# Scatter-add of gated expert rows into sums in DRAM, and the output projection inside the experts' block

### What is the reference?

```python
x = L0_attn_x
xn = _layernorm(x, axis=-1)
x = x + _L0_attn_ref(xn, ...) + _L0_ffn_ref(xn, ...)
...
def _L0_attn_ref(x, Wq, bq, Wk, bk, Wv, bv, Wo, bo, et_gate, is_gate, time_bias):
    ...
    context = jnp.matmul(attn, V)
    context = context.transpose(0, 2, 1, 3, 4).reshape(Bb, Tt, D)
    return context @ Wo.T + bo
...
def _L0_ffn_ref(x, w_router, w_gate, w_up, w_down):
    logits = jnp.einsum('th,eh->te', xf, w_router)
    probs = jax.nn.softmax(logits, axis=-1)
    topw, topi = jax.lax.top_k(probs, TOP_K)            # TOP_K = 2
    topw = topw / jnp.sum(topw, axis=-1, keepdims=True)
    onehot = (topi[..., None] == jnp.arange(E)).astype(x.dtype)
    combine = jnp.einsum('tk,tke->te', topw, onehot)
    gate = jax.nn.silu(jnp.einsum('th,eih->eti', xf, w_gate))
    up = jnp.einsum('th,eih->eti', xf, w_up)
    down = jnp.einsum('eti,ehi->eth', gate * up, w_down)
    out = jnp.einsum('eth,te->th', down, combine)
```

### What does the change do?

The gate of each row is stored beside its token number, and ScalarE multiplies the expert row by it when it copies it out of PSUM. GpSimd's indirect DMA no longer writes the row to a place of its own: it adds it to the token's row of sum_dram, a tensor in DRAM that GpSimd fills with x beforehand. Spare rows of a tile go to 128 rows behind the tokens. The combine phase is no longer a block of its own: its engine programs run at the end of the experts' block, its SBUF tensors lie where the weights of gate and up lay, its PSUM tensors are those of the experts. It loads the context (all of it, after the last tile's gate and up products), then the sums (after the last scatter), and adds the bias and the projection. The late weights are loaded by GpSimd's queue, ahead of its scatters, and are stored and loaded in rows of 1 KB. The last tile's copies are reordered a little.

```diff
...
 GUW = 2 * I
 GK = KT * GUW
 WSLOTS = 3
+PIECE = 256
 HALF_AT = NI * P - IC
 TBLEN = 448
 TBW = TBLEN + 2
...
             link(nc.vector.tensor_tensor(ssum[:], best[:, :, 0], best[:, :, 1], ALU.add))
             link(nc.vector.reciprocal(wsum[:], ssum[:]))
             for k in range(TOPK):
-                link(nc.vector.tensor_tensor(mem["gate_w"][:, k, :], best[:, :, k], wsum[:], ALU.mult))
+                link(nc.vector.tensor_tensor(mem["gates"][:, k, :, 1], best[:, :, k], wsum[:], ALU.mult))
 def positions(nc, mem, pool, chain):
...
     link(eng.tensor_copy(mem["tile_expert"][:], past[:, :, 0]))
     link(eng.tensor_scalar(past[:, :, 0], past[:, :, 0], float(1 - E // 2), 0.0, ALU.add, ALU.max))
     link(eng.tensor_scalar(past[:, :, 0], past[:, :, 0], 1.0, 16.0 * (E // 2), ALU.min, ALU.mult))
-    link(eng.tensor_scalar(past[:, :, 0], past[:, :, 0], 1.0, None, ALU.add))
+    link(eng.tensor_scalar(past[:, :, 0], past[:, :, 0], 16.0, None, ALU.add))
     link(eng.tensor_copy(mem["tile_loads"][:], past[:, :, 0]))
...
                 pool.wait_ge(sem["zeroed"], 16 * c + 16)
             pool.dma_start(mem["ids_dram"], io["spare_rows"]).then_inc(sem["ids_set"], 16)
+            pool.dma_start(mem["sum_dram"][NTOK:NTOK + P], mem["zero"][:, 0, :]).then_inc(sem["sums_set"], 16)
             positions(nc, mem, pool, sem["position_chain"])
             pool.wait_ge(sem["ids_set"], 16)
...
                         ap=mem["pos"][:, k, t:t + 1], axis=0), mem["xn"][:, t, :], None)\
                         .then_inc(sem["scattered"], 16)
                     pool.indirect_dma_start(mem["ids_dram"], bass.IndirectOffsetOnAxis(
-                        ap=mem["pos"][:, k, t:t + 1], axis=0), mem["token_rows"][:, k, t:t + 1], None)\
+                        ap=mem["pos"][:, k, t:t + 1], axis=0), mem["token_rows"][:, k, t, :], None)\
                         .then_inc(sem["ids_scattered"], 16)
             pool.wait_ge(sem["scattered"], 16 * TOPK * NT)
             pool.wait_ge(sem["ids_scattered"], 16 * TOPK * NT)
-            pool.dma_start(mem["row_of"][:], mem["ids_dram"][0:NTILE * P].rearrange("(t p) o -> p (t o)", p=P),
+            pool.dma_start(mem["row_of"][:], mem["ids_dram"][0:NTILE * P].rearrange("(t p) o -> p t o", p=P),
                            allow_slow_non_contiguous=True)\
-                .then_inc(sem["rows_loaded"], 16)
+                .then_inc(sem["w_late"], 16)
             for e in range(E):
                 owner, slot = (e + E // 2) % E, e % (E // 2)
...
                 nc.gpsimd.tensor_tensor(lo, raw, hi, ALU.subtract).then_inc(sem["gu_split"], 1)
                 pool.wait_ge(sem["gu_split"], 2 * e + 2)
                 if e < E // 2:
-                    pool.dma_start(mem["w_split"][slot], mem["w_all"][:, at:at + 2 * GK].bitcast(FP32)).then_inc(sem["w_stored"], 16)
+                    pool.dma_start(mem["w_split"][slot].rearrange("c p f -> p c f"), mem["w_all"][:, at:at + 2 * GK].bitcast(FP32)
+                                   .rearrange("p (c f) -> p c f", f=PIECE)).then_inc(sem["w_stored"], 16)
                     pool.wait_ge(sem["w_stored"], 16 * (slot + 1))
-            pool.wait_ge(sem["rows_loaded"], 16)
+            rows = lambda dram: dram[0:NTOK].rearrange("(n p) d -> p n d", p=P)
+            pool.dma_start(rows(mem["sum_dram"]), rows(io["x"])).then_inc(sem["sums_set"], 16)
+            pool.wait_ge(sem["w_late"], 16)
+            pool.wait_ge(sem["sums_set"], 32)
         def maxT_slot(u):
...
-def phase_experts(nc, io, mem, sem):
+def phase_experts(nc, io, mem, sem, out):
...
         xt = ps("xt", [P, HALF])
         ht = ps("ht", [P, 2, HALF // P, P])
         yp = ps("yp", [P, HALF])
+        tail = Combine(nc, io, mem, sem, out, ht, gu)
         block = ctx.enter_context(nc.Block())
         def down_over(engine, q):
...
                     sp.wait_ge(sem["xT_done"], t + 1)
                     load_tile(mem, sem, sp, t + 1)
                 load_down(t)
+            tail.sync(sp)
         @block.gpsimd
         def _(pool):
+            for e in range(E // 2, E):
+                pool.dma_start(w_all[:, e * 2 * GK:(e + 1) * 2 * GK].bitcast(FP32).rearrange("p (c f) -> p c f", f=PIECE),
+                              mem["w_split"][e - E // 2].rearrange("c p f -> p c f"))\
+                    .then_inc(sem["w_late"], 16)
             for t in range(NTILE):
                 pool.wait_ge(sem["y_ready"], t + 1)
-                pool.indirect_dma_start(mem["y_dram"], bass.IndirectOffsetOnAxis(
-                    ap=mem["row_of"][:, t:t + 1], axis=0), ys[:], None).then_inc(sem["y_stored"], 16)
+                if t:
+                    pool.wait_ge(sem["y_stored"], 16 * t)
+                pool.indirect_dma_start(mem["sum_dram"], bass.IndirectOffsetOnAxis(
+                    ap=mem["row_of"][:, t, 0:1], axis=0), ys[:], None, compute_op=ALU.add).then_inc(sem["y_stored"], 16)
+            tail.pool(pool)
         @block.tensor
         def _(pe):
...
             def gate_up(t):
                 e = pe.value_load(mem["tile_expert"][0:1, t:t + 1], min_val=0, max_val=E - 1)
-                loads = pe.value_load(mem["tile_loads"][0:1, t:t + 1], min_val=1, max_val=16 * E // 2 + 1)
+                loads = pe.value_load(mem["tile_loads"][0:1, t:t + 1], min_val=16, max_val=16 * (E // 2 + 1))
                 pe.wait_ge(sem["w_late"], loads)
                 pe.wait_ge(sem["x_lo"], t + 1)
                 for j in range(2):
...
                             n += 1
                     last.then_inc(sem["y_done" if part else "wd_used"], 1)
-            pe.sem_inc(sem["w_late"], 1)
             x_T(0)
             for t in range(NTILE):
                 if t:
...
                     down(t - 1)
             h_T(NTILE - 1)
             down(NTILE - 1)
+            tail.tensor(pe)
         @block.scalar
         def _(act):
...
                 if t:
                     act.wait_ge(sem["y_stored"], 16 * t)
-                nc.scalar.activation(ys[:], yp[:, 0:D], ACT.Copy).then_inc(sem["y_ready"], 1)
-            for e in range(E // 2, E):
-                act.dma_start(w_all[:, e * 2 * GK:(e + 1) * 2 * GK].bitcast(FP32), mem["w_split"][e - E // 2])\
-                    .then_inc(sem["w_late"], 16)
+                nc.scalar.activation(ys[:], yp[:, 0:D], ACT.Copy, scale=mem["row_of"][:, t, 1:2].bitcast(FP32))\
+                    .then_inc(sem["y_ready"], 1)
             copy_x(0)
             act.wait_ge(sem["pads_zeroed"], 1)
             for t in range(NTILE):
...
                     copy_x(t + 1)
                 if t:
                     copy_y(t - 1)
+            copy_w(NTILE - 1, 0)
             copy_h(NTILE - 1)
-            for part in range(2):
-                copy_w(NTILE - 1, part)
+            copy_w(NTILE - 1, 1)
             copy_y(NTILE - 1)
+            tail.scalar(act)
         @block.vector
         def _(dve):
...
                 hidden(t, 1)
                 if t + 1 < NTILE:
                     rest_x(t + 1)
+            rest_w(NTILE - 1, 0)
             rest_h(NTILE - 1)
-            for part in range(2):
-                rest_w(NTILE - 1, part)
-def phase_combine(nc, io, mem, sem, out):
...
+            rest_w(NTILE - 1, 1)
+            tail.vector(dve)
+class Combine:
+    def __init__(self, nc, io, mem, sem, out, ct, op):
+        self.nc, self.io, self.mem, self.sem = nc, io, mem, sem
+        self.ct = ct[:].rearrange("p s i q -> p s (i q)")[:, :, 0:KT * P].rearrange("p s (k q) -> p s k q", k=KT)
+        self.op = op
+        self.t = mem["tail"]
+        rows = lambda dram: dram[0:NTOK].rearrange("(n p) d -> p n d", p=P)
+        self.sum_rows, self.out_rows = rows(mem["sum_dram"]), rows(out)
+        self.ctx_rows = mem["ctx_dram"].rearrange("(s b g) h (r q) d -> g b s r h (q d)", s=2, b=2, q=HD)
+    def sync(self, sp):
+        sem, t = self.sem, self.t
+        sp.wait_ge(sem["gate_up"], 2 * NTILE)
+        sp.dma_start(t["wo"][:], self.io["w_o"]).then_inc(sem["wo_loaded"], 16)
+        for g in range(GU):
+            for b in range(2):
+                for s in range(2):
+                    sp.dma_start(t["cin"][64 * b:64 * b + 64, g, s], self.ctx_rows[g, b, s]).then_inc(sem["in_loaded"][g], 16)
+            if g == 0:
+                sp.dma_start(t["bo"][:], self.io["b_o"].partition_broadcast(P)).then_inc(sem["bo_loaded"], 16)
+        sp.wait_ge(sem["y_stored"], 16 * NTILE)
+        for q in range(NT // 4):
+            sp.dma_start(t["sums"][:, 4 * q:4 * q + 4, :], self.sum_rows[:, 4 * q:4 * q + 4, :])\
+                .then_inc(sem["sums_loaded"][q], 16)
+        for j in range(NT // 2):
+            sp.wait_ge(sem["res_ready"], j + 1)
+            sp.dma_start(self.out_rows[:, 2 * j:2 * j + 2, :], t["res"][:, 2 * j:2 * j + 2, :])\
+                .then_inc(sem["out_stored"], 16)
+        sp.wait_ge(sem["out_stored"], 16 * (NT // 2))
+    def pool(self, pool):
+        sem, t = self.sem, self.t
```

(93 more changed lines are left out.)

159 lines of the change are left out of this document (removed).

### What does the profiler show before the change?

How to read it: one execution, slowest core, us unless ns; L and a number is a source line. 1 busy time by engine, 2 the same in 40 slices (tenths; PEclk the granted TensorE clock), 3 DMA queues, 4 the chain that set the end, 5 groups by cost and what they waited for, 6 DMA issues and landing times. The chain is left out here.

```text
span 1587.1 us, 34417 instructions
## 1 busy us (share of the span) xinstructions
PE 1388.6 (87%) x12848; PEld 935.2 (59%) x12848; DVE 1130.2 (71%) x2645; ACT 876.5 (55%) x1252; POOL 444.7 (28%) x425
## 2 busy tenths in 40 slices
PE   1777469999999999999999996699999999999565
PEld 1665124444444444444444434699999999999554
DVE  2455879999899999999999910366666666666368
ACT  2223017777677777777777783355555555555211
POOL 7651316777642436000000000011111111111254
PEclk8888559999999999999999998899999999999767
DMA  3574552565566665333123005555444554455498
GB/s 107 182 214 148 120 160 63 85 101 95 96 102 207 168 194 118 49 49 46 28 30 48 9 7 211 211 156 160 151 153 149 160 158 150 150 155 160 117 261 227
DMA packets 192254, 204.60 MB, mean 129 GB/s; under 512 B 84942, under 2 KB 166400, under 8 KB 189922
## 3 DMA queue, kind: packets, MB, share of 16 engines
q1 hardware_dynamic: 175250, 131.36, 35.3%
q0 software_dynamic: 16128, 59.42, 11.9%
q10 hardware_dynamic: 720, 11.67, 1.8%
HBM read 137.98 MB, written 64.38 MB: 128 GB/s over the span
## 5 line engine op out<-in xcount | busy, mean ns | idle before, releaser
L932 ACT ACTIVATE probs<-sc 128x1024 f32<-128x1024 f32 x512 | 523.3, 1026 | 208.1 <-PE sc L848 152.8
L965 DVE CUSTOM_DVE_ANT_0 biased<-sm,bias_qk 128x512 bf16<-128x512 f32 x576 | 374.6, 689 | 35.0 <-PE sm L805 27.4
L1106 PE MATMUL gu<-w_all,x_hi 128*128 x1136 | 292.2, 330 | 3.2 <-DVE x_lo L1210 3.2
L1083 POOL DMA_INDIRECT y_dram<-ys,row_of x71 | 68.2, 960 | 786.0 <-ACT ys L1182 786.0
L805 PE MATMUL sm<-stack 62*128 62x512 f32 x1024 | 235.8, 456 | 39.0 <-DVE rowmax L968 18.7
L832 PE MATMUL sc<-stack 64*128 64x512 f32 x1024 | 258.2, 501 | 6.6 <-DMA stack<-maxT 6.6
L968 DVE TENSOR_REDUCE rowmax<-sm 128x1 f32<-128x512 f32 x384 | 247.5, 686 | 11.3 <-PE sm L805 5.2
L832 PEld LDWEIGHTS sc<-stack 64*128 64x128 f32 x1024 | 96.0, 184 | 214.0 <-issue 187.9
L1106 PEld LDWEIGHTS gu<-w_all,x_hi 128*128 128x128 f32 x1136 | 201.7, 190 | 3.8 <-issue 3.8
L1106 PE MATMUL gu<-w_all,x_lo 128*128 x568 | 184.1, 324 | 0.0
L1223 DVE TENSOR_TENSOR h_lo<-ht,h_hi 128x384 fp32r<-128x384 f32 x142 | 72.6, 552 | 155.3 <-ACT h_hi L1175 155.3
(11 more groups left out here) (171 smaller groups left out, 1900.6 us busy)
## 6 DMA issues: line engine op xcount, KB each, us to landing
wd_raw<-w_dn_in SPq DMA_DIRECT2D x142, 384.0 KB, 3.7
stack<-qk_dram SPq DMA_DIRECT2D x192, 128.0 KB
qk_dram<-w_gu SPq DMA_DIRECT2D x32, 512.0 KB, 2.9
w_raw<-w_gu_in POOLq DMA_DIRECT2D x8, 1408.0 KB, 8.0
w_split<-w_all POOLq DMA_DIRECT2D x4, 2816.0 KB, 11.2
w_all<-w_split ACTq DMA_DIRECT2D x4, 2816.0 KB, 20.3
xs_dram<-w_gu POOLq DMA_DIRECT2D x18, 512.0 KB, 3.3
xs<-xs_dram SPq DMA_DIRECT2D x71, 128.0 KB, 3.2
```

The costliest lines, as they stand in the source:

```text
L932: nc.scalar.activation(probs[:, step % 2, 2 * hp:2 * hp + 2, :], sc[:, 2 * hp:2 * hp + 2, :], ACT.Exp, scale=1.0 / SCALE_INV).then_inc(sem ...
L965: nc.vector.tensor_tensor_reduce(biased[:, slot], sm[:, slot, :], table, 1.0, LOWEST, ALU.add, ALU.max, to).then_inc(sem["ring_free"], 1)
L1106: last = nc.tensor.matmul(gu[:, 2 * j + which, 0:IC], x[:, k, :], w_all[:, bass.ds(e * (2 * GK) + at, IC)], start=(i == 0), stop=(i == 3 * ...
```

### How long did it take before?

| what | value |
| --- | --- |
| time, median of 3 runs | 1592.41 us (1592.33 to 1595.63) |
| the profiled execution's own time | 1589.89 us |
| its span in the profile | 1587.1 us |
| PE busy | 1388.6 us (87%) |
| DVE busy | 1130.2 us (71%) |
| ACT busy | 876.5 us (55%) |
| POOL busy | 444.7 us (28%) |
| DMA moved | 204.60 MB, mean 129 GB/s |
| w_all<-w_split, 4 loads of 2816.0 KB by ScalarE's queue | 20.3 us from issue to landing, median |
| wd_raw<-w_dn_in, 142 loads of 384.0 KB | 3.7 us from issue to landing, median |

### Faster or slower?

The edit saved 2.7% of the run time.

The changed kernel takes 1555.54 us (median of 4 runs, 1553.57 to 1560.07), the kernel before 1594.02 us in the same comparison. The ratio is 0.9732, with a 95% interval of 0.9689 to 0.9774: faster by 2.3 to 3.1%. The profiled execution took 1554.42 us, with a span of 1552.5 us, against 1587.1 us of before: 34.6 us less.

What follows compares the result with a forecast made beforehand. The prediction took the combine at the end as bound by its bytes, at 306 GB/s with full DMA engines. Its terms summed as 1592.4 - 36 + 3 + 1 = 1560 us, with a range of 1543 to 1600 us.

Steps and rivals of the forecast that it cites:

- bytes set the length of the tail: End of the kernel, the combine: 12 MB moved instead of 20 MB at the same rate, about 40 us; minus 36 us.
- two of five: End of the kernel, the combine: two of five VectorE steps go, as does the barrier; no separate size given.
- The last scatter was to land: End of the kernel: the sums can't come before the last scatter has landed, near 1496 us.
- TensorE's 32 tiles: End of the kernel, the combine: at that clock they need about as long as the 12 MB, about 40 us.
- the start of the experts: First two scatters: fairer sharing in 1 KB rows, but first scatter behind 11 MB in its queue; plus 3 us for worse rows.
- The fair sharing: Start of the experts: late weights in 1 KB rows share more fairly with the down weights they crowd out; no separate size.
- the scatters: The 71 scatters of the experts: an addition in DRAM takes 5.5 us, still hidden in 6.8 us, few late; plus 1 us.
- The strongest way to a slower kernel: Experts' scatters: additions land after 7.5 us or so, ScalarE waits every tile, about 1630 us; slower given 0.18.

### Why was the prediction right in its total, and wrong in its reason?

The forecast was 1560 us, 32 us less than before. The measured median is 1555.54 us against 1594.02 us, ratio 0.9732 (0.9689 to 0.9774). The total held; of its terms one had a mechanism that the runs don't bear out, one the wrong sign, and one stretch of the kernel was not in it.

**The main cause.** All of the gain, 40.2 us of the trace, is made behind the last scatter, where the time to the end fell from 95.5 to 55.3 us. Of the parts that were put back into the changed kernel, VectorE's gating steps cost most. Since ScalarE multiplies by the gate when it copies a row out of PSUM, and the DMA adds the rows, VectorE has three steps for a pair of token tiles instead of seven. With four such steps alone put back, this stretch took 78.9 us, 23.6 more, with VectorE busy for 10.00 of 10 us; with a separate block and 8 MB of loads put back as well, leaving the steps out took it from 92.3 to 74.6 us. About half of the 23.6 us is there because two such steps take 2.88 us beside GpSimd's additions and 0.87 us without them. The second part is the joined block: with the last stage in its own block the stretch took 70.8 us, 15.5 more, since the context was asked for 7 us after the last scatter and not 8 us before it, and the sums queued behind it. The 8 MB of loads alone cost 4.5 us.

With block, steps and bytes put back together it was 92.3 us, near the 95.5 us of the kernel before. That doesn't settle what held the kernel before, as the two tails are built differently: VectorE began on the sums 35.5 us after the last scatter there and took 3.4 us for a pair, where in the kernel before it began after 24.5 us and took 4.3 us. In the kernel before VectorE was busy for 40.4 of 50 us only, and the chain that ended last went round a loop of 13.6 us for three pairs: store, load of the next inputs into the freed buffer (5.5 us), transposes, projection, VectorE's sums. The change took this loop away together with the steps. No experiment put it back, so its share of the 40.2 us isn't known.

**The step that failed: bytes set the length of the tail.** The prediction read full DMA engines, 306 GB/s, as what held the stage, and took 12 MB instead of 20 MB at that rate as the saving. But with 8 MB of loads put back the stretch grew by just 4.5 us, with the DMA engines at 385 GB/s and a share of 1.09 and TensorE still busy for over 9 of 10 us. With the separate block and the 8 MB put back, so 20 MB behind a barrier as before, it took 74.6 us and not 95.5. Beside the block and the steps the 8 MB cost nothing (92.3 us with them, 93.5 us without). So neither is 306 GB/s a ceiling nor are 20 MB enough for 95.5 us. Whether the transfers' time held the kernel before in its loop of four buffers stays open. VectorE's steps were named, as two of five, without a price. They were four of seven, and 38.3 of VectorE's 59.7 us in that stage: with the bytes gone and the steps kept, VectorE's work alone would have been longer than the 40 us forecast for the bytes.

That the size came out near, -36 us forecast and -40.2 us measured, is in part luck, as two errors met. The last scatter was to land 4 us after its start and took 10.1 us beside the loads of the context. In the other direction, TensorE's 32 tiles were put at about 40 us at the clock of the kernel before; the granted clock rose to 1.00 from 0.74, and from the first pair's addition to the last VectorE took 34.1 us, in a chain of ScalarE, VectorE and TensorE of 2.25 us for a pair.

**The term with the wrong sign: the start of the experts.** The prediction gave +3 us, since the first scatter would stand behind the late weights in its own queue. It did: it took 14.9 us to land, and ScalarE waited 5.4 us for it. But the down weights, which had held up the first tile for 17.6 us before, now held the first tiles up for 3.9 us at a time, 10.8 us in all, and the second scatter came 4.1 us earlier after attention's last matmul. With the rows of 22 KB put back, in the same queue, this was lost (52.3 us against 47.1). The fair sharing was foreseen, its worth was not.

**The term that held: the scatters.** An addition in DRAM was put at 5.5 us to landing, hidden in a period of 6.8 us. It measured 4.9 us at the median, and from the second to the last scatter both kernels took 474.0 us, where the prediction added 1 us. The strongest way to a slower kernel, additions of 7.5 us and a wait in every tile, didn't come: the slowest between 1100 and 1470 us took 6.4 us.

**The stretch that was missing: attention.** The change also fills the sums with x, 4 MB from DRAM to DRAM in the middle of attention, and the prediction counted nothing for it. Attention took 809.4 us instead of 801.2, and 806.4 to 809.9 us in six more kernels with that copy and the short rows. With the copy alone moved to the end of attention it took 800.5 us, and the kernel 1542.32 us. In the changed kernel 5.8 us were lost while the copy ran: TensorE waited 3.97 us for a transfer of 8 KB between two units, and the granted clock, 1.00 until TensorE stopped, was 0.50 in the 6 us from 656 us on. Over all of attention TensorE was busy for 749.4 us against 746.7 us, so about 3 of the 8 us are slower work and the rest is waiting. But the copy isn't shown as the cause of all that attention lost. In five of the eight kernels that have it in the middle, attention had lost 5.7 to 12.1 us before it was issued and at most 0.4 us while it ran; there TensorE waited for the same small transfers in the time in which GpSimd moves the expert weights, which it does in the kernel before too. There is one trace of attention before the change, from a run of 1589.89 us, and other runs of that kernel took up to 1607.86 us. So how much of the 8 us the change costs, and how much of the late copy's gain is the copy, stays open.

### What carries over to other kernels?

A DMA share near 1 says that there is traffic, not that the traffic sets the pace; before its bytes are priced, add up each engine's work for one unit of the loop, since the next floor may lie just under it, and follow the chain round one unit, since a wait for a free buffer ties transfers and engines together. When parts are put back into the new kernel and the old time returns, look whether it is made up in the old way. Price every transfer that a change adds, also one in a quiet queue far from the place of the gain: small transfers that the critical engine needs may wait beside it. And before a difference of one stretch between two traces is given to an edit, see at which point of the stretch it arises, and whether other kernels with the same code show it there. In a stage that begins with loads, ask which of them need nothing from the stage before, and issue them ahead of its end.

### What did the runs show of the hardware?

- The indirect DMA with an addition occupied GpSimd for 1547 ns where the plain one took 958 ns, and landed in 4.9 us instead of 4.2 us at the median. The prediction had put the landing at 5.5 us and counted nothing for the issue.
- Two VectorE steps of 128x256 with both tensors in SBUF (SCALAR_TENSOR_TENSOR) took 0.87 us, and 2.88 us while GpSimd's additions of 128x512 ran back to back. VectorE's additions that read PSUM took 0.68 us for 128x512 in both cases.
- Late weights of 11 MB in rows of 1 KB landed in 24.4 us at the median by GpSimd's queue, in rows of 22 KB by ScalarE's in 20.3 us; ScalarE's longest wait for the 384 KB of down weights beside them fell from 17.6 to 3.9 us. It was 19.3 us with rows of 22 KB by GpSimd's queue, so the rows and not the queue changed it. The Trainium skill, DMA: Bandwidth & Descriptors, section "Queues, rings and completion order", says that each DMA engine takes turns between its queues packet by packet; the waits agree with that, if a turn with long rows is a longer one, which no run here shows by itself.
- The first scatter, issued 25 us after the late weights in the same queue, took 14.9 us to land, 0.7 us after the last of these weights; the next ones took 3.9 and 4.3 us. The Trainium skill, DMA: Bandwidth & Descriptors, section "Two DMAs through the same engine are not ordered", has it that within one queue of one DMA engine descriptors start in order. The trace agrees, with these 14.9 us.
- Loads of the sums, 512 KB each to 128 partitions, ran at 385 GB/s with a DMA share of 1.09; those of the context, 256 KB each to 64 partitions, ran at 227 and 229 GB/s with a share of 1.11, both in pieces of 1 KB. A full share stood for two quite different rates; what makes the difference wasn't tested.
